# Graph attention on one core: the matrix products recut into four 64 by 64 tiles, the masks of the TensorE-masked tiles widened by ScalarE, one exponential for them

**Trace summary.** How to read it: one execution, slowest core, us unless ns; L and a number is a source line. 1 busy time by engine, 2 the same in 40 slices (tenths; PEclk the granted TensorE clock), 3 DMA queues, 4 the chain that set the end, 5 groups by cost and what they waited for, 6 DMA issues and landing times.

```text
span 3011.2 us, 51885 instructions
## 1 busy us (share of the span) xinstructions
PE 2872.9 (95%) x17728; PEld 1090.8 (36%) x17728; DVE 1969.0 (65%) x2226; ACT 1826.4 (61%) x1728; POOL 1745.5 (58%) x796
## 2 busy tenths in 40 slices
PE   7879999998999899999999999999999999999998
PEld 3335555554444323333323323323323332332332
DVE  7873333333444477777777777786777877787776
ACT  2442222222222478768868867876876886886785
POOL 0200000000222488879869978887987997897786
PEclk9989999998999999999999999999999999999998
DMA  7225555552000100100100010010010001000000
GB/s 213 76 94 209 190 189 198 187 203 85 29 35 36 56 4 8 39 25 5 39 30 4 19 40 15 12 33 25 5 44 25 5 26 40 8 18 33 22 1 22
DMA packets 95144, 176.63 MB, mean 59 GB/s; under 512 B 27728, under 2 KB 44112, under 8 KB 93904
## 3 DMA queue, kind: packets, MB, share of 16 engines
q1 hardware_dynamic: 94928, 173.83, 16.9%
HBM read 127.14 MB, written 46.66 MB: 58 GB/s over the span
## 4 chain that ended last, share of the span: by engine, by line
PE 83%; DVE 6%; issue 5%; POOL 2%; ACT 2%; DMA 1%; SPq 0%; DVEq 0%; ACTq 0%; POOLq 0%
PE bank L1275 27%; PE score L1239 21%; PE score L1124 14%; PE score L1203 6%; PE score L1253 5%; PE score L1191 3%; PE score L1259 3%; POOL work L504 2%; DVE work L1039 2%; PE score L1095 2%; ACT score L672 1%; PE bank L1284 1%; PE score L1109 1%; PE bank L1109 1%; DVE nodes L828 1%
## 5 line engine op out<-in xcount | busy, mean ns | idle before, releaser
L504 POOL TENSOR_TENSOR work<-work 128x1024 f32<-128x1024 f32 x672 | 1583.8, 2357 | 191.5 <-DVE work L1039 144.8
L672 ACT ACTIVATE score<-score,small 128x1024 f32<-128x1024 f32 x1024 | 1186.0, 1174 | 322.4 <-PE score L1239 301.7
L1039 DVE TENSOR_TENSOR work<-score,wide 128x1024 f32<-128x1024 f32 x736 | 883.7, 1220 | 156.1 <-ACT score L672 126.1
L1239 PE MATMUL score<-wide 64*128 64x512 f16 x6144 | 759.6, 378 | 52.1 <-DVE work L1039 44.7
L1275 PE MATMUL bank<-work,nodes 128*64 128x512 f32 x2944 | 737.3, 605 | 11.0 <-DVE work L1039 10.9
L1239 PEld LDWEIGHTS score<-wide 64*128 64x128 f16 x6144 | 254.4, 94 | 717.7 <-issue 232.9
L486 POOL TENSOR_TENSOR wide<-wide 128x512 bf16 (+1 forms) x64 | 66.4, 1038 | 772.6 <-issue 579.0
L1124 PE MATMUL score<-wide,work 128*128 128x512 f16 x2048 | 488.6, 379 | 14.8 <-DVE wide L832 14.8
L989 DVE SCALAR_TENSOR_TENSOR work<-score,work 128x1024 f32<-128x1024 f32 x256 | 313.2, 1223 | 218.7 <-ACT score L672 218.7
L671 ACT ACTIVATE wide<-score,small 128x1024 f32<-128x1024 f32 x288 | 346.7, 1204 | 101.4 <-PE score L1253 79.6
L1275 PE MATMUL bank<-wide,nodes 128*64 128x512 f32 x1152 | 296.1, 593 | 0.0
(11 more groups left out here) (114 smaller groups left out, 1791.2 us busy)
## 6 DMA issues: line engine op xcount, KB each, us to landing
work<-in_adj_dram SPq DMA_DIRECT2D x128, 512.0 KB, 6.1
adjt_dram<-work SPq DMA_DIRECT2D x32, 512.0 KB, 2.7
wide<-adjt_dram SPq DMA_DIRECT2D x32, 512.0 KB, 3.4
nodes<-in_x_dram SPq DMA_DIRECT2D x8, 1024.0 KB, 13.3
work<-in_x_dram SPq DMA_DIRECT2D x32, 256.0 KB, 2.7
x_dram<-nodes SPq DMA_DIRECT2D x32, 256.0 KB, 2.0
q_dram<-wide SPq DMA_DIRECT2D x32, 256.0 KB, 2.0
wide<-q_dram SPq DMA_DIRECT2D x32, 256.0 KB, 2.6
```

What stands on the lines that cost most here:

```text
L504: nc.gpsimd.tensor_tensor(pool_sum, pool_sum, prob[:, shared_place(k) % PB, :, :], ALU.add).then_inc(pool_added, 1)
L672: nc.scalar.activation(sc, sc, ACT.Exp, bias=neg_shift, scale=alpha).then_inc(s_exp, 1)
L1039: nc.vector.tensor_tensor(prob[:, place % PB, :, :].rearrange("p h (t n) -> p h t n", t=TB), score[at % SB][:, :, :].rearrange("p h (t n) ...
L1239: last = nc.tensor.matmul(score[buf][:, e, :], keys[rows, ks, r, kt * P:(kt + 1) * P], qs[r][rows, s, :], start=n == 0, stop=n == 2 and kt ...
```

**Old kernel.**

| what | value |
|---|---|
| median time | 3011.18 us |
| the profiled execution: its own time, and its span | 3012.99 us, 3011.2 us |
| PE busy over the span | 2872.9 us (95%) |
| DVE, ACT, POOL busy over the span | 65%, 61%, 58% |
| of 1100 to 2990 us: PE, DVE, ACT, POOL busy | 1837.1, 1426.3, 1475.0, 1597.0 us |
| scores, L1239 PE | 759.6 us |
| values' products, L1275 PE, both groups | 737.3 + 296.1 us |
| masking of own tiles, L1253 PE | 179.6 us |
| second exponential and all shared ones, L672 ACT; first one of own tiles, L671 | 1186.0 us; 346.7 us |
| flips of mask bytes, L979 DVE | 53.7 us |

**Task.**

```python
h = relu(layernorm(x))
keys    = einsum('nj,hjk->hnk', h, Wks)          # 8 heads, 4096 x 64 each
queries = einsum('nj,hjk->hnk', h, Wqs)
values  = einsum('nj,hjk->hnk', h, Wvs)
atts = einsum('hqk,hmk->hqm', queries, keys) / 8
atts = atts - 1e16 * (1 - adj)[None]             # adj: 4096 x 4096, 0 or 1
atts = softmax(atts, axis=-1)
x = x + einsum('hqm,hmk,hko->qo', atts, values, Wo)
```

**Modification.** The array is used as four tiles of 64 rows by 64 columns in all three kinds of product. A step's scores take 12 matmuls in place of 6 (head e in rows, half f of the keys in columns), its values' product 4 calls in place of 2 (half f of the keys in rows, head e in columns; each float32 call is two matmuls), and the two halves of the keys gather in two PSUM banks, which ScalarE and VectorE copy and add once for each pair of heads. Blocking an own tile still takes 4 matmuls, now two in each of two turns with the product of an older step between them; their operand is a bfloat16 tile that ScalarE makes from the mask bytes, four steps ahead. An own tile gets one exponential, to SBUF, with the factor 64 in its bias; VectorE sums it from there, and its PSUM slot is free after the exponential. Which steps are own now differs by pair of heads. The denominators' product takes a score slot (with an empty slot in two of four pairs) and ScalarE copies it to SBUF. The queries have two buffers in place of four, each loaded one pair of heads ahead.

```diff
-OWN = (5, 9, 11, 15, 19, 21, 25, 29, 31)
-SHARED = [k for k in range(N // P) if k not in OWN]
+OWN = ((5, 9, 11, 15, 19, 21, 25, 29, 31),
+       (6, 8, 10, 14, 18, 20, 24, 28, 30),
+       (6, 8, 10, 14, 18, 20, 24, 28, 30),
+       (5, 9, 11, 15, 19, 21, 25, 29, 31))
+OWN_STEPS = [r * NT + kt for r in range(PAIRS) for kt in OWN[r]]
+SHARED_STEPS = [k for k in range(PAIRS * NT) if k not in OWN_STEPS]
+OWN_PAIR, SHARED_PAIR = len(OWN[0]), NT - len(OWN[0])
...
-        qs = [part(wide, at * KB, 2 * KB, FP16).rearrange("p (s n) -> p s n", s=2) for at in (92, 94, 80, 82)]
+        qs = [part(wide, at * KB, 2 * KB, FP16).rearrange("p (s n) -> p s n", s=2) for at in (92, 94)]
+        rden = part(wide, 80 * KB, 2 * KB, F32)
+        missing = part(wide, 82 * KB, 2 * KB, BF16).rearrange("p (b t n) -> p b t n", b=2, t=TB)
...
+        LEAD = 4
+        COPY, JOIN, BOTH, SUM_UP, INVERT, DIVIDE, HIGH, LOW = 1, 1, 2, 4, (6, 8, 10, 13), 14, 16, 17
         after = {20: (0, 1), 27: (2, 3)}
         ring = []
         for k in range(STEPS):
             ring.append(("scores", k))
             for r in after.get(k, ()):
                 ring.append(("output", r))
+            if k % NT == SUM_UP:
+                ring.append(("sums", (k // NT - 1) % PAIRS))
+                if k // NT % 2 == 0:
+                    ring.append(("nothing", None))
         TOGETHER = 2
         assert len(ring) % SB == 0 and len(ring) % TOGETHER == 0
+        assert all(ring.index(("scores", k)) % TOGETHER == TOGETHER - 1 for k in OWN_STEPS)
...
+            def copy_denominators(qb, r, src):
+                if r == 0:
+                    for q in range(PAIRS):
+                        act.wait_ge(q_out[q], 16 * (NB + 1))
+                act.wait_ge(den_done, 1 + PAIRS * qb + r + 1)
+                act.wait_ge(ot_done, 1 + PAIRS * qb + r)
+                nc.scalar.copy(rden, src).then_inc(den_copied, 1)
             def attention_high(qb, r):
                 act.wait_ge(divided, PAIRS * qb + r + 1)
-                nc.scalar.copy(ot_pair[:, r, 0, :], bank[7]).then_inc(ot_high, 1)
+                nc.scalar.copy(ot_pair[:, r, 0, :], rden).then_inc(ot_high, 1)
+            def make_missing(qb, k, first):
+                place = own_place(k)
+                if k < NT:
+                    act.wait_ge(mask_in[k // KC], 16 * (qb + 1))
+                if place >= 2 or not first:
+                    act.wait_ge(s_ready, STEPS * (qb + 1) + own_step(place - 2) + 1)
+                nc.scalar.activation(missing[:, place % 2, :, :], mask[:, :, k % NT, :], ACT.Copy,
+                                     bias=1.0, scale=-1.0 / EDGE_BYTE).then_inc(missing_made, 1)
             def exps(qb, first):
                 for at, (kind, k) in enumerate(ring):
-                    if kind == "output":
+                    if kind == "sums":
+                        if k < PAIRS - 1:
+                            copy_denominators(qb, k, score[at % SB][:, 0, :])
+                        elif not first:
+                            copy_denominators(qb - 1, k, score[at % SB][:, 0, :])
+                    if kind != "scores":
                         continue
+                    if k + LEAD in OWN_STEPS:
+                        make_missing(qb, k + LEAD, first)
                     act.wait_ge(s_ready, STEPS * (qb + 1) + k + 1)
                     sc = score[at % SB][:, :, :]
-                    if k % NT in OWN:
+                    if k in OWN_STEPS:
                         place = own_place(k)
-                        used = own_tile(place - OB)
+                        used = own_step(place - OB)
                         if place >= OB or not first:
                             act.wait_ge(pv_done, PB + STEPS * qb + used + 1)
-                        nc.scalar.activation(own_prob[place % OB], sc, ACT.Exp, bias=neg_shift, scale=alpha).then_inc(own_exp, 1)
-                    nc.scalar.activation(sc, sc, ACT.Exp, bias=neg_shift, scale=alpha).then_inc(s_exp, 1)
-                    if k % NT == 1 and k > NT:
-                        copy_attention(qb, k // NT - 1, first)
-                    elif k == 1 and not first:
-                        copy_attention(qb - 1, PAIRS - 1)
+                            act.wait_ge(p_masked, STEPS * (qb + 1) + used + 1)
+                        if place % OWN_PAIR == 1 and (k > NT or not first):
+                            act.wait_ge(o_whole, PAIRS * qb + k // NT)
+                        nc.scalar.activation(own_prob[place % OB], sc, ACT.Exp, bias=own_shift, scale=alpha).then_inc(s_exp, 1)
+                    else:
+                        nc.scalar.activation(sc, sc, ACT.Exp, bias=neg_shift, scale=alpha).then_inc(s_exp, 1)
+                    if k % NT == COPY and k > NT:
+                        copy_upper(qb, k // NT - 1, first)
+                    elif k == COPY and not first:
+                        copy_upper(qb - 1, PAIRS - 1)
...
-            def flip(qb, c):
-                dve.wait_ge(mask_in[c], 16 * (qb + 1))
-                for kt in OWN:
-                    if kt // KC == c:
-                        words = mask_words[:, :, kt, :]
-                        nc.vector.tensor_scalar(words, words, -1.0, 257.0 * EDGE_BYTE, ALU.mult, ALU.add).then_inc(flipped, 1)
-            def add_own(qb, k, sc):
+            dve.sem_inc(lower_copied, 1)
+            def lower(r):
+                return own_prob[own_place(r * NT + OWN[r][-1]) % OB][:, 0, :]
+            def copy_lower(qb, r):
+                dve.wait_ge(pv_done, PB + STEPS * qb + (r + 1) * NT)
+                dve.wait_ge(p_masked, STEPS * (qb + 1) + r * NT + OWN[r][-1] + 1)
+                nc.vector.tensor_copy(lower(r), bank[7]).then_inc(lower_copied, 1)
+            def both_halves(qb, r):
+                dve.wait_ge(lower_copied, 1 + PAIRS * qb + r + 1)
+                dve.wait_ge(o_copied, 1 + PAIRS * qb + r + 1)
+                nc.vector.tensor_tensor(ot[:, r, :], ot[:, r, :], lower(r), ALU.add).then_inc(o_whole, 1)
+            def add_own(qb, k):
+                p = own_prob[own_place(k) % OB]
                 pair = PAIRS * qb + k // NT
-                if k % NT == OWN[0]:
+                if own_place(k) % OWN_PAIR == 0:
                     dve.wait_ge(den_done, pair + 1)
-                    nc.vector.tensor_scalar(own_sum, sc, float(EDGE_BYTE), None, ALU.mult).then_inc(p_masked, 1)
+                    nc.vector.tensor_copy(own_sum, p).then_inc(p_masked, 1)
                 else:
-                    dve.wait_ge(p_masked, STEPS * (qb + 1) + own_tile(own_place(k) - 1) + 1)
-                    nc.vector.scalar_tensor_tensor(out=own_sum, in0=sc, scalar=float(EDGE_BYTE), in1=own_sum,
-                                                   op0=ALU.mult, op1=ALU.add).then_inc(p_masked, 1)
+                    dve.wait_ge(p_masked, STEPS * (qb + 1) + own_step(own_place(k) - 1) + 1)
+                    nc.vector.tensor_tensor(own_sum, p, own_sum, ALU.add).then_inc(p_masked, 1)
...
+                if k in OWN_STEPS:
+                    pe.wait_ge(missing_made, len(OWN_STEPS) * qb + own_place(k) + 1)
+                settled(pe)
                 for n, (ks, s) in enumerate(((0, 0), (0, 1), (1, 0))):
                     for e in range(2):
                         rows = slice(e * HD, (e + 1) * HD)
-                        last = nc.tensor.matmul(score[buf][:, e, :], keys[rows, ks, r, kt * P:(kt + 1) * P],
-                                                qs[r][rows, s, :], start=n == 0, stop=n == 2 and kt not in OWN)
-                if kt not in OWN:
+                        for f in range(2):
+                            cols = slice(f * HD, (f + 1) * HD)
+                            last = nc.tensor.matmul(score[buf][cols, e, :], keys[rows, ks, r, kt * P + f * HD:kt * P + (f + 1) * HD],
+                                                    qs[r % 2][rows, s, :], start=n == 0, stop=n == 2 and k not in OWN_STEPS)
+                if k in OWN_STEPS:
+                    last = block_out(k, buf, 0)
+                    last.then_inc(own_scored, 1)
+                else:
                     last.then_inc(s_ready, 1)
-            def block_out(qb, k, buf):
-                r, kt = k // NT, k % NT
-                if r == 0:
-                    pe.wait_ge(flipped, len(OWN) * qb + OWN.index(kt) + 1)
-                    settled(pe)
-                for e in range(2):
-                    for f in range(2):
-                        cols = slice(f * HD, (f + 1) * HD)
-                        last = nc.tensor.matmul(score[buf][cols, e, :], blocker[:, cols], mask_float[:, :, kt, :], start=False, stop=True)
-                last.then_inc(s_ready, 1)
+            def block_out(k, buf, turn):
+                for f in range(2):
+                    rows, e = slice(f * HD, (f + 1) * HD), f ^ turn
+                    last = nc.tensor.matmul(score[buf][rows, e, :], blocker[rows, rows], missing[rows, own_place(k) % 2, :, :],
```

(109 more changed lines are left out.)

43 lines of the change are left out of this document (25 added, 18 removed).

**After the run.** Run time went up by 8.3%.

The changed kernel takes 3260.46 us (median of 4 runs, 3252.85 to 3264.99) against 3011.52 us for the kernel before beside it: a ratio of 1.0829, 95% interval 1.0812 to 1.0845, about 249 us slower. The forecast was 2908 us.

What follows compares the result with a forecast made beforehand. TensorE was taken to bound the changed stage, busy 1837.1 of 1890 us. Its saving of 128 us, less some 25 us for GpSimd's lag and extra pair work, left about 103 us: 2908 us, range 2865 to 2985.

Steps and rivals of the forecast that it cites:

- ScalarE loses the second exponential, VectorE the flips of 53.7 us; neither sets the end, but the slots come free earlier.: Own tiles on ScalarE and VectorE: less work for both, score slots free earlier, no time of its own in the sum.
- some 25 us: Taken off the gain for GpSimd's lag through product buffers and VectorE's waits, and for extra slots and copies each pair.
- The streaming term: TensorE, two steps without an own tile: 3.27 us falls to 3.02 as tiling changes vanish, 0.25 us saved.
- the masking keeps its time: TensorE, masking of own tiles: keeps its 4 matmuls and its time, so no gain or loss.
- the 128 us: TensorE's whole saving, 512 x 0.25 us, or 4 us of each pair of heads.
- The rival named for a slower kernel: TensorE: added matmuls and weight loads don't hide, 20 ns each, 77 us more, 3088 us; slower by over 0.2%: 0.15.

**Why the prediction was wrong.**

**The main cause.** The changed kernel is slower (3260.5 against 3011.5 us) because VectorE now adds the own tiles' exponentials from SBUF to a sum in SBUF while GpSimd's additions read SBUF too, and each of the two shuts the other out while it runs (222 of the 223 additions that began under one of GpSimd's ended 1.08 to 1.22 us after it, where one takes 1.22 us alone). VectorE's addition went from 1223 to 2322 ns (256 of them counted, 281 us) and GpSimd's from 2357 to 2676 ns (672, 214 us). The slots of the scores come free late, and TensorE's idle time ahead of the score matmuls rose from 52 to 268 us. With GpSimd's additions replaced by constant writes of the same length (2376 ns) the changed kernel took 3027 us with an addition of 1224 ns, and the kernel before with the same writes 2981 us: 203 of the 249 us are gone with the reads. With only the own tiles' sum and its one exponential moved to SBUF, in the kernel before, the time was 3159 us, so that piece by itself costs 150 us. The Trainium skill, SBUF — State Buffer, section Who interferes with whom, states it as a rule: a VectorE instruction with two SBUF inputs contends with a GpSimd instruction that reads SBUF, not with one that only writes. The runs agree, 2322 ns against 1224.

**The step that failed: "ScalarE loses the second exponential, VectorE the flips of 53.7 us; neither sets the end, but the slots come free earlier."** The operand's move from PSUM to SBUF was put at nothing, without a reason: the prediction says what the two engines lose, and not which memory the addition now reads and who else reads there. The addition grew by 1.10 us, VectorE's masking came late behind it, and the slots came free later: TensorE's waits for them went from 44.7 to 240.4 us.

**GpSimd was named, but for its lag and not for its reads.** The prediction took off some 25 us, because GpSimd, near saturation, would lag and hold VectorE through the product buffers, and for the extra slots and copies at each pair of heads. The lag is no more than that: with constant writes as long as the additions the changed kernel took 3027 us, with the additions cut to 8 columns 2995, and the kernel before 2981 and 2969. That is 32 and 11 us for the length, and the 32 hold a copy of VectorE that waits for the writes too. The reads, which cost 203 us, were not in the sum.

**The streaming term was right in the steady state: 0.25 us for each two steps.** Two steps without an own tile took 3.27 us before and 3.01 us with quadrants throughout (with the own sum from PSUM and both turns of masking together), where 3.02 was forecast; in the changed kernel itself the median is 3.04 us. That the masking keeps its time was right as well: two steps with an own tile took 3.67 us before and 3.42 us after, where nothing waited, so it adds 0.40 and 0.38 us. But the 128 us did not come even without the contention. With the constant writes the changed kernel has 61.9 us for each pair of heads and 4.3 us of TensorE idle, the kernel before 60.3 and 1.1; its busy time is 1.7 us lower, not 4, and its idle time 3.2 us higher. Part of the idle time is visible: a new wait of the values' product for VectorE's copy of the second bank at each pair's start (36.2 us in all), and more waits for slots (68.6 against 33.0 us). Why the busy time fell by 2.3 us a pair less than forecast wasn't separated by a run; the granted clock (0.98 over the changed kernel, 0.99 over the one before with these writes) may be part of it, the masking's own time is not.

**The rival named for a slower kernel was the wrong one.** Twice as many matmuls and weight loads hide completely: 40 matmuls in 3.01 us show no exposed 20 ns each.

**What the order of the masking costs stays open.** With the second turn of masking right behind the first the time was 3238 us, 22 less. That halved the own exponentials' wait for it (451 to 223 us), but two steps with an own tile then took 3.78 us in place of 3.42, an estimated 104 us of TensorE in all, so the 22 us are a net figure. With the sum back on PSUM in the changed kernel it was 3223 us: both additions were quick again, but VectorE then waited 389 us for the second exponential. With both edits it was 3186 us. Of the 176 us that stay there above the kernel before, the early turn may be the largest piece, by that estimate up to 104 us; how much of it reached the time no run shows. How the rest divides isn't settled by a run: the longer hold of the own slots, the second bank's copy, and two more operations with two SBUF operands at each pair's end (2.4 us for a division that takes 0.68 alone) all stand in it.

**What to carry to other kernels.**

Before a second operand of a VectorE instruction moves from PSUM to SBUF, look at what GpSimd does at that time: a VectorE operation with one operand in PSUM ran beside GpSimd undisturbed here (1223 ns), with both in SBUF it took 2322 ns and stretched GpSimd's by 14%. Taking away the pass of ScalarE that kept one operand in PSUM (333 us of work of an engine that was 61% busy) made the kernel before 150 us slower. To test such a cause, replace the other engine's instruction by one as long that reads nothing; cutting the waiting instruction short leaves the wait (a division cut to 8 columns took 166 ns at best and 1976 in the median). And an edit meant to undo a piece must be priced as well: putting the masking's second turn early cost TensorE an estimated 104 us, beside the wait that it shortened.

**What the runs showed of the hardware.**

The exclusion is whole: it is by instruction, not a shared rate. Of the two additions, the one that began first ran its usual time (VectorE's 1.21 us in the median of 26), and the other ended about its own time after it (222 of 223 of VectorE's 1.08 to 1.22 us after GpSimd's, GpSimd's 2.21 to 2.23 us after VectorE's). The shortest own additions took 1205 ns, the longest 3426; with GpSimd only writing, the same line has no long ones:

```profile
L1045 DVE TENSOR_TENSOR work<-wide,work x256: 1162/1225/1227, 1035.2 to 2994.3; 128x1024 f32<-128x1024 f32 x128
```

A plain copy of float32 from SBUF to SBUF, the first of each pair's own sum, behaves otherwise. First with GpSimd's sum cut to 8 columns, then with GpSimd only writing:

```profile
L1038 DVE COPY work<-wide x32: 693/694/695, 1032.2 to 2920.3; 128x1024 f32<-128x1024 f32 x32
```

```profile
L1042 DVE COPY work<-wide x32: 694/1651/2832, 1029.3 to 2951.3; 128x1024 f32<-128x1024 f32 x32
```

Hardly disturbed, it takes 694 ns for 1024 columns, much less than the addition's 1225, and it does wait for GpSimd's writes (median 1651 ns), which the addition doesn't: all 32 began under a write and ended 0.54 to 0.68 us after it. The same section of the Trainium skill says that copies can enter a two-port mode, and that VectorE in such a mode contends with GpSimd, the one that issues second being blocked until the first is done; the two lines agree.
